# Layer 0 of a two-layer attention network: the sums of squares of two head pairs taken together, at two places of a unit instead of four

### What is the reference?

```python
def _rmsnorm(x, w):
    rms = jnp.sqrt(jnp.mean(x * x, axis=-1, keepdims=True) + EPS)
    return x / rms * w
...
# 16 heads of 128
q = (x @ Wq.T).reshape(B, T, H, hd)
k = (x @ Wk.T).reshape(B, T, H, hd)
v = (x @ Wv.T).reshape(B, T, H, hd)
q = _rmsnorm(q, gq)
k = _rmsnorm(k, gk)
...
scores = jnp.einsum('bhqd,bhkd->bhqk', q, k) * scale
...
attn = jax.nn.softmax(scores.astype(jnp.float32), axis=-1).astype(q.dtype)
out = jnp.einsum('bhqk,bhkd->bhqd', attn, v)
...
return out @ Wo.T
```

### What does the change do?

The sums of pair 0 move from behind tile 2 to behind tile 4, where those of pair 1 already stand, and the sums of pair 2 move to behind the outputs, where those of pair 3 stand. This is done in units 1 to 15; unit 0 is left as it was. The matmuls, their operands and what each waits for stay the same.

```diff
@@ -626,6 +626,10 @@
                                            start=(k == 0), stop=(k == KD - 1))
                     mm.then_inc(proj_sum.sem, 1)
 
+            def pair_sums(unit, pairs):
+                for pair in pairs:
+                    square_sums(unit, pair)
+
             def square_sums(unit, pair):
                 pe.wait_ge(proj_kept.sem, unit * TILES + 2 * pair + 2)
                 if pair == 0 and not (isinstance(unit, int) and unit == 0):
@@ -759,24 +763,22 @@
                 if tail:
                     down_turn(c - 1, 0)
                 qk_tiles(i, 1, (2,))
-                square_sums(2 * i + 1, 0)
                 if tail:
                     down(c - 1, 0)
                 qk_tiles(i, 1, (3,))
                 if ffn:
                     turn_x1(c)
                 qk_tiles(i, 1, (4,))
-                square_sums(2 * i + 1, 1)
+                pair_sums(2 * i + 1, (0, 1))
                 qk_tiles(i, 1, (5,))
                 if tail:
                     down_turn(c - 1, 1)
                 qk_tiles(i, 1, (6,))
-                square_sums(2 * i + 1, 2)
                 qk_tiles(i, 1, (7,))
                 if tail:
                     down(c - 1, 1)
                 outputs(2 * i)
-                square_sums(2 * i + 1, 3)
+                pair_sums(2 * i + 1, (2, 3))
                 if first:
                     pe.wait_ge(raw_sum_on.sem, 3)
                     pe.wait_ge(v_kept.sem, V_TILES * T // 2)
@@ -784,17 +786,13 @@
                     emb()
                 scores(2 * i + 1, False)
                 turn_squares(2 * i + 1)
-                qk_tiles(i + 1, 0, (0, 1, 2))
-                square_sums(2 * i + 2, 0)
-                qk_tiles(i + 1, 0, (3, 4))
-                square_sums(2 * i + 2, 1)
+                qk_tiles(i + 1, 0, (0, 1, 2, 3, 4))
+                pair_sums(2 * i + 2, (0, 1))
                 if ffn:
                     turn_y(c)
-                qk_tiles(i + 1, 0, (5, 6))
-                square_sums(2 * i + 2, 2)
-                qk_tiles(i + 1, 0, (7,))
+                qk_tiles(i + 1, 0, (5, 6, 7))
                 outputs(2 * i + 1)
-                square_sums(2 * i + 2, 3)
+                pair_sums(2 * i + 2, (2, 3))
                 if ffn:
                     turn_yq(c)
                     if not tail:
@@ -819,20 +817,18 @@
                 residual(c, (1,))
                 down_turn(c - 1, 0)
                 qk_tiles(i, 1, (2,))
-                square_sums(v, 0)
                 down(c - 1, 0)
                 qk_tiles(i, 1, (3,))
                 turn_x1(c)
                 qk_tiles(i, 1, (4,))
-                square_sums(v, 1)
+                pair_sums(v, (0, 1))
                 qk_tiles(i, 1, (5,))
                 down_turn(c - 1, 1)
                 qk_tiles(i, 1, (6,))
-                square_sums(v, 2)
                 down(c - 1, 1)
                 qk_tiles(i, 1, (7,))
                 outputs(u)
-                square_sums(v, 3)
+                pair_sums(v, (2, 3))
                 scores(v, False)
                 turn_squares(v)
                 pe.wait_ge(ms_on.sem, UNITS)
```

### What did one profiled run look like?

How to read it: one execution, slowest core, us unless ns; L and a number is a source line. 1 busy time by engine, 2 the same in 40 slices (tenths; PEclk the granted TensorE clock), 3 DMA queues, 4 the chain that set the end, 5 groups by cost and what they waited for, 6 DMA issues and landing times.

```text
span 1375.2 us, 25134 instructions
## 1 busy us (share of the span) xinstructions
PE 1296.0 (94%) x9490; PEld 928.7 (68%) x9490; DVE 1147.1 (83%) x2960; ACT 775.0 (56%) x1490; POOL 134.2 (10%) x152
## 2 busy tenths in 40 slices
PE   6999999999899999999998668889999999999988
PEld 2444444688788878787786444657777868686867
DVE  4899999689898989898979798488888887888775
ACT  3999999764556565656554734535353444434213
POOL 0000000001011010101011010001111111010100
PEclk9999999999999999999999889998999999999999
DMA  9433333611202011110124100000000000000000
GB/s 382 119 73 75 76 100 95 197 33 46 70 1 78 19 61 46 33 47 32 48 82 169 62 8 1 32 8 16 1 24 1 24 4 21 9 9 9 8 1 23
DMA packets 26533, 73.65 MB, mean 54 GB/s; under 512 B 3992, under 2 KB 5156, under 8 KB 25136
## 3 DMA queue, kind: packets, MB, share of 16 engines
q1 hardware_dynamic: 25840, 71.10, 16.7%
q10 hardware_dynamic: 576, 0.98, 0.2%
HBM read 49.26 MB, written 22.81 MB: 52 GB/s over the span
## 4 chain that ended last, share of the span: by engine, by line
PE 78%; DVE 16%; ACT 4%; issue 2%; DMA 0%; SPq 0%; DVEq 0%; ACTq 0%
PE psum L623 14%; PE psum L973 9%; PE psum L732 8%; PE psum L577 7%; PE psum L944 7%; DVE work L1841 4%; PE psum L671 4%; PE psum L987 3%; PE psum L550 3%; PE psum L559 3%; PE psum L1012 3%; PE psum L636 2%; PE psum L681 2%; PE psum L890 2%; PE psum L967 1%
## 5 line engine op out<-in xcount | busy, mean ns | idle before, releaser
L623 PE MATMUL psum<-h_all,w_big 128*128 128x256 f32 x1024 | 241.3, 384 | 1.8 <-ACT work L1277 1.8
L623 PEld LDWEIGHTS psum<-h_all,w_big 128*128 128x128 f32 x1024 | 188.1, 190 | 41.4 <-issue 15.2
L1841 DVE SCALAR_TENSOR_TENSOR work<-work,taps 128x248 f32<-128x248 f32 (+30 forms) x558 | 149.5, 352 | 0.0
L577 PE MATMUL psum<-w_big,h_all 128*64 128x512 f32 x512 | 124.1, 607 | 0.0
L944 PE MATMUL psum<-work,w_big 128*128 128x256 f32 x512 | 120.7, 383 | 0.5 <-DVE gru_mem L2440 0.5
L732 PE MATMUL psum<-w_big,gru_mem 128*128 128x256 f32 x512 | 113.6, 379 | 0.5 <-ACT gru_mem L1323 0.5
L973 PE MATMUL psum<-w_big 128*128 128x256 f32 x448 | 107.3, 391 | 0.0
L944 PEld LDWEIGHTS psum<-work,w_big 128*128 128x128 f32 x512 | 96.1, 191 | 16.0 <-DVE gru_mem L2440 3.4
L732 PEld LDWEIGHTS psum<-w_big,gru_mem 128*128 128x128 f32 x512 | 96.9, 190 | 14.7 <-ACT gru_mem L1323 0.6
L973 PEld LDWEIGHTS psum<-w_big 128*128 128x128 f32 x448 | 85.1, 194 | 19.5 <-issue 7.7
L2438 DVE TENSOR_TENSOR gru_mem<-psum,trig 128x256 f32<-128x256 f32 x128 | 53.9, 421 | 47.6 <-PE psum L944 44.6
(11 more groups left out here) (347 smaller groups left out, 2556.3 us busy)
## 6 DMA issues: line engine op xcount, KB each, us to landing
value_rows<-w_emb SPq DMA_DIRECT2D x128, 128.0 KB, 2.3
work<-value_rows SPq DMA_DIRECT2D x16, 1024.0 KB, 5.9
w_big<-in_Wq SPq DMA_DIRECT2D x2, 2048.0 KB, 16.7
w_big<-in_Wo SPq DMA_DIRECT2D x2, 2048.0 KB, 21.6
out<-w_big SPq DMA_DIRECT2D x15, 256.0 KB, 2.0
x_res<-out SPq DMA_DIRECT2D x15, 256.0 KB, 2.7
w_big<-in_Wv SPq DMA_DIRECT2D x1, 2048.0 KB, 17.2
w_big<-in_Wk SPq DMA_DIRECT2D x1, 2048.0 KB, 23.9
```

The costliest lines, as they stand in the source:

```text
L577: mm = pe.matmul(bank(4 + n)[j * B:(j + 1) * B, :], h_all[:, k, :, 2 * pair + j], w_big[:, 2, k * H * HD + n * 512:k * H * HD + (n + 1) * ...
L623: mm = pe.matmul(bank(n % 2)[:, o * TA:(o + 1) * TA], w_big[:, s, k * H * HD + at:k * H * HD + at + HD], h_all[:, k, bass.ds(i * BA, BA), ...
L1841: ins = dve.scalar_tensor_tensor(dst[:, :, lag:], src[:, :, :T - lag], tap, dst[:, :, lag:], ALU.mult, ALU.add)
```

### How fast was the old version?

| | |
|---|---|
| median of 3 runs | 1378.1 us (1375.42 to 1379.53) |
| the profiled execution | 1376.97 us, span 1375.2 us |
| TensorE matmul busy | 1296.0 us, 94% |
| VectorE busy | 1147.1 us, 83% |
| ScalarE busy | 775.0 us, 56% |
| chain that ended last | TensorE 78%, VectorE 16%, ScalarE 4%, issue 2% |
| mean granted TensorE clock | 0.981 of full speed |
| matmuls of the sums of squares | 512, from 241.9 to 740.2 us |

### What did the forecast say?

TensorE, busy for 100.00 of 100 us between 500 and 600 us, was taken as the bound; 30 joins at 0.27 us each, 8.1 us in all, gave a forecast of 1370 us, range 1365 to 1377.

### What happened to the run time?

New time over old: 0.9954, so close to no change.

The changed kernel took 1372.05 us (median, 1371.33 to 1374.52) against 1379.63 us for the kernel before in the same rounds: a ratio of 0.9954, interval 0.994 to 0.9968. Timed once more it took 1370.81 against 1377.15 us, ratio 0.9949 (0.9931 to 0.9968).

A forecast was written before the change was run, and what follows sets the result against it.

The forecast's parts named there:

- The saving of a join: In units 1 to 15, taking two blocks of sums together saves TensorE 0.27 us; 30 x 0.27 = 8.1 us.
- Nothing will wait: Units 1 to 15: TensorE's saving reaches the end; tile 4's square, 1.26 us behind the sums' start, should not wait.
- The way to slower: Joined sums stall tile 4's eviction and VectorE's softmax delays outputs: 1 us a unit, 15 us lost; chance 0.05.

### Why the prediction came true in its total, and which step of it failed

The change made the kernel faster because two blocks of sums that stand together cost TensorE, the engine that bounds this part, about 0.3 us less than two apart; it saved only half of that because the outputs (probabilities times values) came to wait for ScalarE, 4.4 us in all. A unit is eight heads of one chunk of tokens; in it TensorE makes eight tiles of queries and keys, numbered 0 to 7, and sums the squares of four pairs of heads, 0 to 3. Below, a "join" is two blocks of sums of squares taken together, and "the stretch" is layer 0 from its first sums of squares to the outputs of its last unit, 515.17 us in the kernel before and 511.12 us in the changed one.

**The saving of a join: right, a little low.** The forecast was 0.27 us for each of 30 joins on TensorE, 8.1 us in all, built from the trace: 0.57 us for a pair of heads alone, 0.43 us for one that follows directly on another, and 0.10 us of the neighbouring tile at each border. After the change two pairs took 1.00 us, which is 0.57 + 0.43. With only the 16 joins of the odd units the stretch was 4.25 us shorter than before, 0.27 us a join. With all 30, and with ScalarE's order changed so that the outputs no longer wait (the spread of the probabilities ahead of tile 6, the eviction of tile 7 behind the first two outputs), it was 7.99 us shorter, again 0.27 us a join. That this meets 8.1 so closely is partly luck: that trace lost 1.7 us in one tile at half clock. In a chunk of two units without such a loss its four joins saved 1.19 us, 0.30 us each. The Trainium skill, "TensorEngine Tiling (Array Packing)", section "Tiling Modes", states that changing the tiling mode drains TensorE. The trace agrees as far as it goes: the sums use groups of 32 columns and the tiles all 128, and a block alone costs 0.14 us more than its streaming and up to 0.21 us in its neighbours. No run here shows that draining is what this time goes to.

**"Nothing will wait": wrong, and this is the step that failed.** The prediction looked at one new wait, the square of tile 4 for the sums of pair 0, and rightly found room there (the square began 1.25 us behind the start of the sums, 1.26 us before). Beyond that it held that what TensorE saves reaches the end, because TensorE was busy for 100.00 of 100 us; a wait of the outputs stood only in its way to slower, blamed on VectorE and given little chance. It did not ask what the removed block between tiles 6 and 7 had been covering. There ScalarE copies and squares tile 6 and then spreads the probabilities, 2.2 us, and the outputs need them; TensorE had 2.40 us of work meanwhile, the sums of pair 2 and tile 7. Without those sums it has tile 7 alone and waits 0.59 us as a rule, 4.4 us in the seven even units from 2 to 14. The change therefore shortened the stretch by 4.05 us and not by 8.1.

That this wait is the cause, four runs show. With the joins in the odd units alone the stretch was 4.25 us shorter, with the joins in the even units alone 0.38 us longer and with the same seven waits. With the whole change but pair 2 put back between tiles 6 and 7 in the even units it was 6.25 us shorter. Fewer joins saved more, because the work in the gap stayed. It was ScalarE's order and not VectorE's softmax: with TensorE's order as in the changed kernel and the spread moved ahead of tile 6 on ScalarE, the seven waits were gone and 7.99 us were saved, although ScalarE then waited 0.71 us for VectorE. One of the seven, 0.92 us in unit 4, is an exception in part: there ScalarE itself waited 0.47 us for VectorE ahead of the spread, and the kernel before already had a wait of 0.35 us. The Trainium skill, "TensorE: Matmul & The Clock Gate", section "Architectural detail: the array is 16× 32×32, not 1× 128×128", has ScalarE and VectorE as strict FIFO. The trace agrees: in the changed kernel VectorE's transposed half was ready at 558.73, and ScalarE still did the square of tile 6 first, at 559.09, and turned to that half at 559.57.

**Why the total still came close.** The kernel took 1372.05 us where 1370 was forecast with a range of 1365 to 1377, a ratio of 0.9954 (0.994 to 0.9968) where 0.994 was forecast. Of the mean difference of 6.2 us over the 49 runs with a clock on record, 4.05 us are the stretch that was changed. The other 2 us lie outside it, in code that was not touched. They go with TensorE's clock: the changed kernel ran at a mean clock of 0.9823, the kernel before at 0.9804, and at the same clock the two differ by 3.4 to 4.7 us. The unchanged kernel before, profiled twice, took 618.10 and 620.91 us behind the stretch, with 48.3 and 55.0 us of it at half clock. Why the changed kernel had the better clock stays open, and the 2 us are barely clear of the noise, as both comparisons have intervals that begin at a saving of 4.4 us. Whether the change makes the better course of the clock more likely is not settled: the kernel with the odd joins alone had 0.984 in each of four runs, the one with the even joins alone 0.978 to 0.984 in ten. The kernel with pair 2 put back had 0.980, no better than the kernel before, and a median 7.55 us lower, 1.3 us more than its stretch, which is within the noise. So the two misses, 4 us too much in the stretch and 2 us not counted outside it, partly cancelled, and that was luck.

**The way to slower** that the prediction named was a stalled eviction of tile 4 and outputs that wait for a late VectorE, 15 us in all. The eviction did not stall. The outputs did wait, but for ScalarE, and for 4.4 us.

### What carries over to other kernels?

A block of work on a saturated engine may be covering a chain on another one. Before taking it out or moving it, list for each gap what the other engines must finish before the next wait, and compare its length with the work that is left in the gap; a wait that stands at zero in the profile may have no slack at all (here 0.07 us, spread over at 562.18 and outputs begun at 562.25). Blocks of narrow matmuls in groups of columns are worth joining, but only where the gap that they leave stays filled, or together with a new order on the engine that then comes last.

### What did the runs show of the hardware that was not expected?

- TensorE's clock fell to half level in layer 1 for a time that differed between runs of one kernel, and with it the total: 1374.0 to 1382.3 us for the kernel before in 38 runs, mean clock 0.977 to 0.984. In the 80 us from 800 us on, TensorE was busy for 62.98 us before at a clock of 0.85, and 62.41 us after at 0.89:

```profile
800.00:880.00 80.00, 62.98 (x348) 41.75 (x350) 63.74 (x176) 32.97 (x64) 4.38 (x6) 0.85 0.04 14
```

```profile
800.00:880.00 80.00, 62.41 (x388) 42.49 (x388) 62.87 (x176) 35.31 (x71) 5.02 (x8) 0.89 0.04 14
```

- In layer 0 the clock fell once, in the trace with the spread of the probabilities ahead of tile 6: TensorE had waited 2.18 us for ScalarE, the granted clock from 361 to 365 us was 0.57, half level (1.2 GHz) for most of these 4 us, and a tile took 3.44 us where it takes 1.73 at full clock. A wait of 1.98 us at the same place of the changed kernel was followed by a clock of 1.00:

```profile
362.00:366.00 4.00, 2.63 (x14) 2.11 (x15) 3.79 (x7) 3.50 (x7) 0.00 (x0) 1.00 0.00 0
```

- At full clock the stretch of layer 0 repeated within 0.16 us in two traces of the changed kernel (511.12 and 510.96 us) and within 0.03 us in two of the kernel before (515.17 and 515.14 us). A difference of 4 us is read there from two traces, while the totals of one kernel scatter over 8 us.
